# Probability rows of a product-key layer, built one token at a time from a 32-bit word

### Which function is being tuned?

```
scores, pk = top_k(all_scores, 8)                     # per token and head
indices = take_along_axis(all_indices, pk)            # expert number, 0 to 4095
w = einsum('btd,bthkd->bthk', hidden, down_embed[indices])
w = silu(w) * softmax(scores)
experts_states = einsum('bthk,bthkd->btd', w, up_embed[indices])
x = x + mlp + experts_states
```

### What does the change do?

One f32 word per token and pick holds the high f16 part of the probability in its upper half and the low part in its lower half (the scale is 2^15 instead of 2^12). A constant table `own_row` holds, for each lane, the block number in the 32 columns of the lane's own token tile and -1 elsewhere. One operation for each group compares `own_row` with the group's block numbers and multiplies the hits by the word; `a_rows` then takes every other f16 of the result. The masked copies on both engines, the comparison and the two multiplications of a build are gone.

```
-        a_sb = s.take(2 * NQ * 2 * BUILD * NI, F16).rearrange("p (n u c) -> p n u c", n=2, u=NQ)
+        a_sb = s.take(2 * BUILD * P).rearrange("p (n g c) -> p n g c", n=2, g=BUILD)
...
         def a_rows(n, part, g):
-            at = (part * BUILD + g) * NI
-            return a_sb[:, n, :, at:at + NI]
+            pairs = a_sb[:, n, g].bitcast(F16).rearrange("p (c s) -> p c s", s=2)
+            return pairs[:, :, 1 - part]
...
-        tab16 = s.take(4 * P, F16).rearrange("p (n t) -> p n t", n=4)
-        hit_i = s.take(BUILD * NI, F16).rearrange("p (g i) -> p g i", g=BUILD)
-        hit_p = s.take(2 * BUILD * NI, F16).rearrange("p (s g i) -> p s g i", s=2, g=BUILD)
+        row_of = s.take(P)
+        column_of = s.take(P, F16)
+        prob_word = s.take(P)
+        prob_parts = prob_word.bitcast(F16).rearrange("p (t s) -> p t s", s=2)
+        own_row = s.take(P)
...
             def scatter(n):
                 pe.wait_ge(sem("a_built"), n // 2 + 1)
-                if n // 2 >= ACT_FROM:
-                    pe.wait_ge(sem("a_masked"), n // 2 - ACT_FROM + 1)
...
-                    copy(tab16[:, 0:2], bank(TABLE_BANK)[:, 0:2 * P].rearrange("p (n t) -> p n t", n=2)).then_inc(sem("tab_ij"), 1)
-                    copy(tab16[:, 2], bank(TABLE_BANK)[:, 2 * P:3 * P], P_SCALE).then_inc(sem("tab_hi"), 1)
+                    copy(prob_parts[:, :, 1], bank(TABLE_BANK)[:, 2 * P:3 * P], P_SCALE).then_inc(sem("tab_hi"), 1)
+                    copy(row_of, bank(TABLE_BANK)[:, 0:P]).then_inc(sem("tab_ij"), 1)
+                    copy(column_of, bank(TABLE_BANK)[:, P:2 * P]).then_inc(sem("tab_ij"), 1)
...
-            def mask_rows(n):
-                act.wait_ge(sem("p_full"), 2 * (n - 2) + 2)
-                act.wait_ge(sem("build_chain"), 3 * n + 3)
-                for u in range(NQ - ACT_MASKS, NQ):
-                    last = copy(a_sb[:, n % 2, u], hit_p.rearrange("p s g i -> p (s g i)"), umask[:, u:u + 1])
-                last.then_inc(sem("a_masked"), 1)
...
             def build(n):
...
-                dve.tensor_tensor(hit_i, iota[:, 0:NI, 0].unsqueeze(1).to_broadcast([P, BUILD, NI]), by_token(0), ALU.is_equal).then_inc(sem("build_chain"), 1)
...
-                for part in range(2):
-                    dve.tensor_tensor(hit_p[:, part], hit_i, by_token(2 + part), ALU.mult).then_inc(sem("build_chain"), 1)
-                dve.wait_ge(sem("build_chain"), 3 * n + 3)
-                for u in range(NQ - ACT_MASKS if n >= ACT_FROM else NQ):
-                    last = dve.tensor_scalar(a_sb[:, n % 2, u], hit_p.rearrange("p s g i -> p (s g i)"), umask[:, u:u + 1], None, ALU.mult)
-                last.then_inc(sem("a_built"), 1)
                 dve.tensor_tensor(b_sb[:, n % 2].rearrange("p (b j r) -> p b j r", b=BUILD // LANES, r=LANES), iota.unsqueeze(1).to_broadcast(in_lanes),
                                   second.unsqueeze(2).to_broadcast(in_lanes), ALU.is_equal).then_inc(sem("b_built"), 1)
+                for g in range(BUILD):
+                    last = dve.tensor_scalar(a_sb[:, n % 2, g], own_row, row_of[:, t0 + g:t0 + g + 1], prob_word[:, t0 + g:t0 + g + 1],
+                                             ALU.is_equal, ALU.mult)
+                last.then_inc(sem("a_built"), 1)
...
             dve.wait_ge(sem("tab_hi"), 1)
-            split(tab16[:, 3], bank(TABLE_BANK)[:, 2 * P:3 * P], P_SCALE, tab16[:, 2]).then_inc(sem("tab_lo"), 1)
+            dve.wait_ge(sem("tab_ij"), 2)
+            split(prob_parts[:, :, 0], bank(TABLE_BANK)[:, 2 * P:3 * P], P_SCALE, prob_parts[:, :, 1]).then_inc(sem("tab_lo"), 1)
```

More of the change, by code:

```diff
@@ L27 @@
 W_SCALE = 2.0 ** 14
-P_SCALE = 2.0 ** 12
+P_SCALE = 2.0 ** 15
 HALVES = ((0, 0), (0, 1), (1, 0))
@@ L49, in dense_kernel @@
 def dense_kernel(nc, x, wwrite, wreadT, scalars, wq, keys, down, up, wg, wu, wd,
-                 ident_d, diffs_d, causal_d, iota_d, rank_d, umask_d, out):
+                 ident_d, diffs_d, causal_d, iota_d, rank_d, own_row_d, out):
     ctx = ExitStack()
@@ L183, in dense_kernel @@
         rank = s.take(TOPK)
-        umask = s.take(NQ)
         scal = s.take(96)
@@ L200, in dense_kernel @@
         WARM_UP = 11
-        ACT_FROM, ACT_MASKS = 5, 2
+        LATE_BUILDS = 5
         UP_BANK = (2, 3)
@@ L305, in _ @@
             sp.wait_ge(sem("warmed"), 1)
-            for dst, src in ((iota.rearrange("p j r -> p (j r)"), iota_d), (rank, rank_d), (umask, umask_d)):
+            for dst, src in ((iota.rearrange("p j r -> p (j r)"), iota_d), (rank, rank_d), (own_row, own_row_d)):
                 sp.dma_start(dst, src).then_inc(sem("const_in"), 16)
@@ L741, in _ @@
                         g_hi(n)
-            def mask_rows(n):
-                act.wait_ge(sem("p_full"), 2 * (n - 2) + 2)
-                act.wait_ge(sem("build_chain"), 3 * n + 3)
-                for u in range(NQ - ACT_MASKS, NQ):
-                    last = copy(a_sb[:, n % 2, u], hit_p.rearrange("p s g i -> p (s g i)"), umask[:, u:u + 1])
-                last.then_inc(sem("a_masked"), 1)
             for k in range(EARLY, len(ITEMS)):
                 g_hi(k)
-                if k in BUILD_AFTER:
-                    mask_rows(ACT_FROM + BUILD_AFTER.index(k))
         @block.vector
@@ L1035, in build @@
                 if n == 0:
-                    dve.wait_ge(sem("tab_ij"), 1)
+                    dve.wait_ge(sem("tab_ij"), 2)
+                    dve.wait_ge(sem("tab_lo"), 1)
                 if n >= 2:
@@ L1040, in build @@
                 in_lanes = [P, BUILD // LANES, P, LANES]
-                second = tab16[:, 1, t0:t0 + BUILD].rearrange("p (b r) -> p b r", r=LANES)
-                def by_token(m):
-                    return tab16[:, m, t0:t0 + BUILD].unsqueeze(2).to_broadcast([P, BUILD, NI])
-                dve.tensor_tensor(hit_i, iota[:, 0:NI, 0].unsqueeze(1).to_broadcast([P, BUILD, NI]), by_token(0), ALU.is_equal).then_inc(sem("build_chain"), 1)
[L1047 to L1052, removed]
-                for part in range(2):
-                    dve.tensor_tensor(hit_p[:, part], hit_i, by_token(2 + part), ALU.mult).then_inc(sem("build_chain"), 1)
-                dve.wait_ge(sem("build_chain"), 3 * n + 3)
-                for u in range(NQ - ACT_MASKS if n >= ACT_FROM else NQ):
-                    last = dve.tensor_scalar(a_sb[:, n % 2, u], hit_p.rearrange("p s g i -> p (s g i)"), umask[:, u:u + 1], None, ALU.mult)
-                last.then_inc(sem("a_built"), 1)
+                second = column_of[:, t0:t0 + BUILD].rearrange("p (b r) -> p b r", r=LANES)
                 dve.tensor_tensor(b_sb[:, n % 2].rearrange("p (b j r) -> p b j r", b=BUILD // LANES, r=LANES), iota.unsqueeze(1).to_broadcast(in_lanes),
                                   second.unsqueeze(2).to_broadcast(in_lanes), ALU.is_equal).then_inc(sem("b_built"), 1)
+                for g in range(BUILD):
+                    last = dve.tensor_scalar(a_sb[:, n % 2, g], own_row, row_of[:, t0 + g:t0 + g + 1], prob_word[:, t0 + g:t0 + g + 1],
+                                             ALU.is_equal, ALU.mult)
+                last.then_inc(sem("a_built"), 1)
             def product(k):
@@ L1202, in _ @@
                 if k in BUILD_AFTER:
-                    build(ACT_FROM + BUILD_AFTER.index(k))
+                    build(LATE_BUILDS + BUILD_AFTER.index(k))
                 if k in (ALL_WHOLE + 1, ALL_WHOLE + 5):
@@ L1300 @@
         ("rank", np.ascontiguousarray(np.broadcast_to(np.arange(8), (128, 8))).astype(np.float32)),
-        ("umask", (lane // PICKS == np.arange(NQ)[None, :]).astype(np.float32)),
+        ("own_row", np.where(lane // PICKS == np.arange(128)[None, :] // NI, np.arange(128)[None, :] % NI, -1).astype(np.float32)),
     ]
```

### What did one profiled run look like?

The page is one execution under the profiler, slowest core; times in us unless marked ns, Lnnn a source line. Parts: engine busy times, 40 slices in busy tenths (PEclk is TensorE's granted clock), DMA queues, the critical chain, the costliest instruction groups (busy, mean ns, idle before and its releaser), DMA issues.

```text
span 227.8 us, 3313 instructions; the slowest of 8 cores (222.0 to 227.8 us)
## 1 busy us (share of the span) xinstructions
PE 183.9 (81%) x1202; PEld 120.8 (53%) x1202; DVE 183.8 (81%) x399; ACT 131.5 (58%) x175; POOL 77.2 (34%) x41
## 2 busy tenths in 40 slices
PE   7399957969997899499986699349698694979992
PEld 2368942433432366177532365134487483969882
DVE  1637777199999999899999999999999999999000
ACT  2594477279378999776992986082643434255000
POOL 0230000009735675822352746053408230304300
PEclk9769996799999999979999799958799799799999
DMA  4999993019900010000000000000000000000000
GB/s 132 222 304 338 319 334 95 0 62 298 374 9 0 20 50 25 0 1 0 3 0 0 0 0 3 0 1 0 3 0 0 4 0 23 3 0 26 23 0 26
DMA packets 5648, 15.36 MB, mean 67 GB/s; under 512 B 1088, under 2 KB 3904, under 8 KB 4224
## 3 DMA queue, kind: packets, MB, share of 16 engines
q1 hardware_dynamic: 5360, 14.89, 21.1%
q10 hardware_dynamic: 272, 0.26, 0.3%
HBM read 14.10 MB, written 0.52 MB: 64 GB/s over the span
## 4 chain that ended last, share of the span: by engine, by line
DVE 49%; PE 9%; issue 7%; ACT 2%; POOL 2%; DVEq 0%; ACTq 0%
PE psum L524 8%; DVE small L1054 7%; DVE late L1086 6%; DVE one_hot L1057 5%; DVE small L1046 5%; DVE one_hot L1059 4%; DVE scaled L1100 4%; DVE embs L282 4%; DVE scaled L1086 2%; DVE small L960 2%; POOL one_hot L1242 2%; DVE one_hot L989 1%; DVE small L803 1%; DVE small L970 1%; DVE zone L978 1%
## 5 line engine op out<-in xcount | busy, mean ns | idle before, releaser
L524 PE MATMUL psum<-embs 128*128 128x256 f16 x384 | 47.1, 287 | 5.4 <-POOL embs L282 2.9
L1233 POOL TENSOR_TENSOR embs<-scaled,embs 128x1024 f16<-128x1024 f32 x16 | 36.1, 2259 | 41.1 <-ACT embs L560 41.0
L332 PE MATMUL psum<-small,embs 128*128 128x512 f16 x192 | 46.6, 394 | 2.3 <-ACT zone L677 2.3
L524 PEld LDWEIGHTS psum<-embs 128*128 128x128 f16 x384 | 39.2, 103 | 12.1 <-issue 3.0
L560 ACT ACTIVATE embs<-scaled 128x1024 f16<-128x1024 f32 x22 | 23.3, 1057 | 22.5 <-DVE scaled L1100 16.1
L332 PEld LDWEIGHTS psum<-small,embs 128*128 128x128 f16 x192 | 18.9, 102 | 24.5 <-ACT zone L677 4.2
L510 PE MATMUL psum<-one_hot 128*128 128x128 f16 x256 | 18.8, 233 | 15.5 <-ACT small L560 6.9
L510 PEld LDWEIGHTS psum<-one_hot 128*128 128x128 f16 x256 | 17.4, 118 | 18.9 <-issue 17.7
L332 PE MATMUL psum<-small,late 128*128 128x512 f16 x96 | 21.6, 379 | 2.6 <-DVE zone L978 2.0
L677 ACT ACTIVATE zone<-psum,small 128x512 f32<-128x512 f32 x32 | 20.9, 680 | 4.5 <-PE psum L332 4.5
L418 PE MATMUL psum<-one_hot,small 128*128 128x512 f16 x48 | 14.2, 453 | 5.0 <-DVE small L771 3.0
(11 more groups left out here) (149 smaller groups left out, 308.8 us busy)
## 6 DMA issues: line engine op xcount, KB each, us to landing
embs<-in_down SPq DMA_DIRECT2D x4, 1024.0 KB, 21.4
embs<-in_up SPq DMA_DIRECT2D x4, 1024.0 KB, 11.1
zone<-in_wg SPq DMA_DIRECT2D x1, 1024.0 KB, 10.8
zone<-in_wu SPq DMA_DIRECT2D x1, 1024.0 KB, 12.8
zone<-in_wd SPq DMA_DIRECT2D x1, 1024.0 KB, 14.5
zone<-in_wq SPq DMA_DIRECT2D x1, 512.0 KB, 10.5
late<-small SPq DMA_DIRECT2D x16, 32.0 KB, 1.9
out<-late SPq DMA_DIRECT2D x4, 128.0 KB, 1.7
```

The lines of the kernel that those rows point to most:

```text
L332: last = pe.matmul(dst, stat(s, k), mov(m, k), start=(n == 0), stop=(n == 3 * ks - 1))
L524: last = pe.matmul(bank(UP_BANK[c % 2])[:, 0:D], g_s[:, c % 2, m, i, :], up_w(w, i), start=(i == 0 and (m, w) == HALVES[0]), stop=(i == NI ...
L1233: pool.tensor_tensor(parts[:, m, 1], scaled[:, m % NSCALED], parts[:, m, 0], ALU.subtract).then_inc(sem("emb_lo"), 1)
```

### What were the times without the change?

| measure | before |
|---|---|
| median of 3 runs | 228.01 us (227.56 to 229.31) |
| the profiled execution's own time | 229.6 us |
| span in the profile, slowest core | 227.8 us |
| spans of the eight cores | 222.0 to 227.8 us |
| TensorE busy | 183.9 us (81%) |
| VectorE busy | 183.8 us (81%) |
| ScalarE busy | 131.5 us (58%) |
| GpSimd busy | 77.2 us (34%) |
| share of VectorE in the chain that ended last | 49% |

### Faster or slower?

New time over old: 1.0281, so slower.

The changed kernel is slower: 234.55 us (median of 4 runs, 233.99 to 234.81) against 228.32 us for the kernel before, measured beside it (median of 4, 227.56 to 229.31). The ratio is 1.0281, with a 95% interval of 1.0241 to 1.0321.

A forecast was written before the change was run, and what follows sets the result against it. The prediction took VectorE to set the pace from about 105 to 203 us: 44.8 us removed against 28.2 us added, 16.6 us off VectorE, about 12 counted, 228 - 12 = 216 us, range 207 to 223.

The forecast's parts named there:

- VectorE sets the end: From about 105 to 203 us VectorE sets the pace, busy 9.66 and 9.50 of 10 us in the two stretches shown.
- 12 of 16.6 us: Of the 16.6 us leaving VectorE, about 12 shorten the kernel, as TensorE's idle time can't all go and ScalarE is full in parts.
- The sum on VectorE, 44.8 us removed: On VectorE the comparison, two multiplications and masked copies go: 11.3 + 16.9 + 16.6 = 44.8 us, part of it waiting.
- The saving of 16.6 us: On VectorE, 44.8 us removed against 28.2 us for 128 added small operations, so about 16.6 us leave.
- The price of a short operation, 220 ns: On VectorE, each of 128 added operations priced from one 128x128 f32 scalar operation, 220 ns; back to back 28.2 us.
- The overlap that the prediction hoped for: On VectorE, if the short operations overlap a little at their ends, more than 16.6 us is saved.
- The masked copies of ScalarE: ScalarE loses six copies of 1.14 us, off the chain, and gains one short table copy, perhaps 0.3 us.
- TensorE reads every other half word without loss: TensorE reads every other half word as moving data; no slowing expected, since weights are already read with gaps.
- The strongest way to a slower kernel that was named: Gaps double 256 scatter matmuls, 15 us on TensorE, and GpSimd's holds eat VectorE's gain: about 232 us; slower by over 1%, 0.07.

### Why was the prediction wrong?

The prediction expected 216 us and was wrong in direction: the kernel went from 228.3 to 234.6 us. The main cause of the loss is that the 128 short VectorE operations are more work than the few wide ones that they replace, on the engine that sets the pace. Below, the builds are all of VectorE's operations that make the two one-hot operands of the scatter matmuls: those that the change replaced, and the one behind the weights (`b_rows`), called the lane rows, which it left alone. They took 54.5 us before the change and 60.9 us after it, waits behind GpSimd included. In a run with GpSimd's subtractions cut to a sixteenth on both sides, so that VectorE hardly waits for them, the builds took 37.1 us without the change and 44.0 us with it, 6.9 us more, and the changed kernel stayed 5.4 us slower. With 24 of the 128 operations left out, which took 6.2 us off VectorE, the changed kernel took 228.5 us, the time of the kernel before.

- **That VectorE sets the end: right.** Leaving out the 24 operations brought the kernel from 234.6 to 228.5 us, nearly all of the 6.2 us. Constants in place of the per-lane scalars took 20.1 us off VectorE's busy time and brought the kernel to about 221 us, 14 us less. The prediction's caution, 12 of 16.6 us, was not what failed.
- **The sum on VectorE, 44.8 us removed: the step that failed.** The three groups that went (the comparison, the multiplications and the masked copies) did have records of 44.8 us, and the prediction said that part of it was waiting. But it subtracted all of it. With GpSimd's subtractions cut those groups took 5.8 + 10.4 + 11.2 = 27.4 us: 17.4 us was waiting behind GpSimd's instructions, and here this did not leave with the operations that waited. The next ones in VectorE's order met GpSimd's instructions instead. After the change the builds still waited 16.9 us, partly in the short operations (2.15 us for one of 0.333) and partly in the lane rows, which went from 9.7 to 15.5 us without being changed. The saving of 16.6 us was this waiting: 27.4 us of work against 28.2 us, the price that the prediction itself gave to the new operations, is no gain. The prediction's terms make 28.2 + 9.7 = 37.9 us for the builds after the change. Measured were 60.9 us, 23.0 us more: 16.9 us of waiting, 5.7 us for the short operations and 0.4 us for the lane rows.
- **The price of a short operation, 220 ns: mis-sized.** The row taken has constants for its scalars, and the new operation reads two scalars for each lane. Its record was 333 ns and its interval, from one start to the next, 0.256 us; with one of the scalars a constant 275 ns and 0.196 us, with both 213 ns and 0.136 us. So each costs 0.06 us, 15.4 us for 128 operations with two. The trace of before held a row of the same kind, which the prediction passed over, the normalisation with two per-lane scalars and 256 columns:

```profile
L799 DVE TENSOR_SCALAR embs<-small 128x256 f32<-128x256 f32 x2 | 0.8, 407 | 0.0
L799 DVE TENSOR_SCALAR embs<-embs,small 128x256 f32<-128x256 f32 x2 | 0.7, 405 | 0.0
```

  The overlap that the prediction hoped for is there (0.256 us is 0.08 less than the record), but the price with it is 128 x 0.256 = 32.8 us, where 28.2 us was counted; with GpSimd's subtractions cut the trace gave 33.9 us.
- **The masked copies of ScalarE: off the chain, as predicted, but not free to remove.** In the last three builds ScalarE made two of four copies; VectorE's short operations now do that work too. By the traces with GpSimd's subtractions cut, one of the first five builds takes 4.9 us before and 5.5 us after, one of the last three 4.2 and 5.5 us: 5 x 0.6 + 3 x 1.3 = 6.9 us. More than half of the added work comes from the three builds in which ScalarE had helped. ScalarE's busy time fell from 131.5 to 125.4 us, and no gain from that shows. No run left ScalarE its copies after the change, so this share is worked out and not tested.
- **That TensorE reads every other half word without loss: right.** With rows that have no gaps the kernel took 234.7 us, against 234.6 with them. The strongest way to a slower kernel that was named, scatter matmuls of twice the length, didn't happen: their mean was 233 ns before (granted clock 0.916) and 237 ns after on a core at 0.904.

The Trainium skill bears on this in "VectorE: DVE Perf Modes", section "The TRN2 errata — SBUF-src ops pay a fixed extra latency per instruction": many small tiles pay it each time, and it advises tiles of 512 elements or more. The trace agrees that much of a short operation's record doesn't go with its columns: with two per-lane scalars, 128 columns took 333 ns and 256 columns 405 to 407. By an estimate from these two rows some 260 of the 333 ns are fixed, and 120 of them came from the per-lane scalars, which that section doesn't price.

### What carries over to other kernels?

Before the records of an operation are booked as a saving, take out what they waited for: a mean far above the median (696 ns against 480 for the masked copies here) was waiting in this kernel, and it passed to the next operations on that engine. As a whole it left only when the other engine's part went too. Take the price of a new operation from a row with the same kinds of operands, per-lane scalars or constants, and not only of the same size. And before an engine with time to spare is relieved of its part, look which engine has to do that work instead.

### What did the runs show of the hardware?

- A short VectorE operation (128 x 128, f32, two steps) starts every 0.136 us with two constants, 0.196 us with one per-lane scalar and 0.256 us with two. The same shape and the same two steps took 213 or 333 ns by where the scalars came from.
- The waiting behind GpSimd was nearly the same total, 17.4 and 16.9 us, for two quite different sets of VectorE operations in the builds. It is no constant: with two constants in the short operations the builds waited some 12 us (40.3 us, less 8 x 2.24 for the short operations and 10.1 for the lane rows), and the scaling of a table took 10.1 us in place of 7.0. With GpSimd's subtractions cut, cores with a granted clock of 0.94 or more had median spans of 198.0 us (203.4 with the change), where the eight cores had 222.0 to 227.8 us (228.1 to 232.2) with them: far more than the change brought or cost. The low parts of the tables and products are left out there, so this shows what the subtractions cost and is no version of the kernel.
- TensorE read f16 rows at every other half word as fast as rows without gaps (means of 253 and 256 ns, at granted clocks of 0.832 and 0.819).
